# ScalarE copies the transposed reciprocals ahead of the transposed exponentials of the same step

**Profile.** The page is one execution under the profiler, slowest core; times in us unless marked ns, Lnnn a source line. Parts: engine busy times, 40 slices in busy tenths (PEclk is TensorE's granted clock), DMA queues, the critical chain, the costliest instruction groups (busy, mean ns, idle before and its releaser), DMA issues.

```text
span 534.1 us, 10009 instructions
## 1 busy us (share of the span) xinstructions
PE 504.5 (94%) x3307; PEld 415.5 (78%) x3308; DVE 350.4 (66%) x859; ACT 277.8 (52%) x520; POOL 182.8 (34%) x235
## 2 busy tenths in 40 slices
PE   8989989998989999989999999978999999999993
PEld 5648968987968877667788788757888888888883
DVE  5976879447456345656677686647776677766660
ACT  2694543215223256656556555335676666676651
POOL 3027539983032023332212210202333333333332
PEclk9998999999999999999999999989999999999999
DMA  8999020000010049200000067620222221222211
GB/s 312 409 339 334 13 80 0 1 1 0 2 39 1 0 180 418 105 32 21 11 22 12 31 208 285 209 72 10 42 40 40 40 35 25 39 40 40 30 21 20
DMA packets 25813, 47.47 MB, mean 89 GB/s; under 512 B 2224, under 2 KB 21168, under 8 KB 25392
## 3 DMA queue, kind: packets, MB, share of 16 engines
q1 hardware_dynamic: 21408, 41.76, 22.2%
q0 software_dynamic: 4080, 5.15, 6.6%
q10 hardware_dynamic: 288, 0.08, 0.1%
HBM read 32.01 MB, written 14.98 MB: 88 GB/s over the span
## 4 chain that ended last, share of the span: by engine, by line
PE 84%; ACT 5%; DVE 5%; issue 2%; DMA 2%; POOL 1%; POOLq 0%; SPq 0%; ACTq 0%; DVEq 0%
PE ps L1843 16%; PE ps L1863 11%; PE ps L1625 8%; PE ps L1730 6%; PE ps L1715 6%; PE ps L1745 6%; PE ps L1688 4%; PE ps L1654 4%; PE ps L1766 3%; PE ps L1851 3%; PE ps L1520 3%; PE ps L1692 2%; PE ps L1709 1%; PE ps L1607 1%; PE ps L1831 1%
## 5 line engine op out<-in xcount | busy, mean ns | idle before, releaser
L1843 PE MATMUL ps<-split,xsT 128*128 128x512 f32 (+1 forms) x414 | 94.7, 382 | 1.0 <-DVE split L1424 1.0
L1843 PEld LDWEIGHTS ps<-split,xsT 128*128 128x128 f32 x414 | 75.8, 190 | 13.2 <-issue 1.2
L1424 DVE TENSOR_TENSOR split<-early,split 128x1408 fp32r<-128x1408 f32 x46 | 72.7, 1622 | 6.4 <-ACT split L888 6.0
L1863 PE MATMUL ps<-mid,work 128*128 x276 | 63.4, 379 | 0.8 <-ACT work L877 0.8
L888 ACT CAST split<-early 128x1408 fp32r x46 | 62.7, 1365 | 1.0 <-issue 1.0
L644 POOL TENSOR_TENSOR rstd<-mhalf 128x1 f32<-128x1 f32 x23 | 21.7, 944 | 120.6 <-ACT work L884 120.6
L1266 DVE TENSOR_REDUCE nmax<-ps 128x1 f32<-128x128 f32 (+7 forms) x64 | 45.4, 752 | 21.2 <-PE ps L1715 20.9
L1863 PEld LDWEIGHTS ps<-mid,work 128*128 128x128 f32 x276 | 52.0, 190 | 7.0 <-issue 1.0
L1406 DVE TENSOR_TENSOR work<-work,ps 128x704 f32<-128x704 f32 x23 | 20.4, 888 | 44.0 <-PE ps L1843 44.0
L873 ACT ACTIVATE work<-ps 128x704 f32<-128x704 f32 x22 | 16.8, 762 | 48.3 <-PE ps L1843 48.3
L645 POOL DMA_INDIRECT out<-work,slot_i x23 | 35.8, 1557 | 4.1 <-issue 1.4
(11 more groups left out here) (259 smaller groups left out, 1130.0 us busy)
## 6 DMA issues: line engine op xcount, KB each, us to landing
early<-m_w SPq DMA_DIRECT2D x16, 704.0 KB, 8.8
expert_in<-pad SPq DMA_DIRECT2D x8, 1040.0 KB, 12.3
mid<-m_w SPq DMA_DIRECT2D x8, 640.0 KB, 5.2
work<-expert_in SPq DMA_DIRECT2D x23, 130.0 KB, 2.9
early<-factors SPq DMA_DIRECT2D x1, 2048.0 KB, 12.0
early<-wq SPq DMA_DIRECT2D x1, 2048.0 KB, 16.2
mid<-f_w SPq DMA_DIRECT2D x1, 2048.0 KB, 20.9
rows<-x_in SPq DMA_DIRECT2D x4, 256.0 KB, 3.7
```

Source lines behind the costliest of these rows:

```text
L1424: V.tensor_tensor(lo, expert_w(e, w), hi.bitcast(F32), ALU.subtract).then_inc(s_wlo[w], 1)
L1843: last = mm(up_flat[:, c0:c1], xsT[px][b][:, k, :], split_w[pw][:, k, c0:c1], start=(k == 0 and px == pw), stop=(k == KD - 1 and px == 1))
L1863: last = mm(ps[:, 6, 0:D], eaT[:, b, c, :], we[:, c, :], start=(c == 0), stop=(c == IB - 1))
```

**Timings so far.**

- median of 3 runs: 534.78 us (534.36 to 536.84)
- profiled execution, its own time: 535.96 us
- its span in the trace: 534.1 us
- TensorE matmuls (PE), busy: 504.5 us, 94%
- VectorE (DVE), busy: 350.4 us, 66%
- ScalarE (ACT), busy: 277.8 us, 52%
- chain that ended last: PE, ACT, DVE: 84%, 5%, 5%

**Reference program.**

```
scores = jnp.einsum('bqgnh,bknh->bnqk', gq, k) / jnp.sqrt(jnp.float32(d_head))
scores = jnp.where(causal, IGNORE, scores)
pattern = jax.nn.softmax(scores, axis=-1)
z = jnp.einsum('bknh,bnqk->bqnh', v, pattern)
attn_out = jnp.einsum('bqnh,nhd->bqd', z, W_O)
```

**Patch.** In the loop of ScalarE over the steps, the copy of the transposed reciprocals of the tile before stands ahead of the copy of the transposed exponentials of the step's first head, where it stood behind it. The copy and its waits are the same, and so are all other engines' instructions.

```diff
             for m in range(STEPS + 6):
                 i, rel = divmod(m, PAIRS)
                 wide = 2 * m > WIDE
+                if rel == 2 and 1 <= i < TT:
+                    reciprocal_rows(i - 1)
                 if 1 <= m <= STEPS:
                     probs_feature_major(2 * m - 2)
-                if rel == 2 and 1 <= i < TT:
-                    reciprocal_rows(i - 1)
                 if m == STEPS + 1:
                     reciprocal_rows(TT - 1)
```

**Effect.** Slower: a run takes 0.66% more time than it did.

The kernel with the change takes 539.08 us (median of 13 runs, 537.38 to 541.47), the kernel before in the same series 535.73 us (13 runs, 534.13 to 536.84): a ratio of 1.0066, 95% interval 1.0052 to 1.0080. The change makes the kernel slower by 0.66%, or 3.5 us by that ratio (3.4 us between the two medians).

The account below looks back on a forecast made before the run. The prediction took TensorE's own stream of transposes and products to set the pace in the changed steps. +5.5 us (tiles 4 to 7) and -2.0 us (tiles 1 to 3) net +3.5 us on 534.8 us; forecast 538.1 us, range 535.8 to 539.9 us.

Parts of the forecast that it names:

- The loss: Step 2 of tiles 4 to 7: TensorE stands some 1.4 us a tile until ScalarE's copies end, +5.5 us over four tiles.
- Nothing downstream takes it back: Tiles 4 to 7: odd copy, exponentials and next step's scores hang on the same transposes, so the +5.5 us stays.
- The strongest other way: Tiles 4 to 7: the stall is taken back, only the three removed waits of tiles 1 to 3 count; about 532.7 us.
- The gain: Step 2 of tiles 1 to 3: most of the attended product's 0.82 us wait goes, about 0.7 us a tile, -2.0 us.
- The sum: Whole kernel: +5.5 us in four tiles and -2.0 us in three, net +3.5 us on 534.8 us.

**Why the prediction was right.**

**The result and its cause.** The kernel became slower by 0.66%, 3.5 us. The main cause: in tiles 4 to 7 ScalarE copies the transposed exponentials of the step's first (even) head only behind the reciprocals' copy, which cannot begin before TensorE has formed the step's scores and transposed the reciprocals. TensorE then stands until the even head's copy is through, because the transposes of the second (odd) head go to the same bank: 1.38 to 1.40 us in each of the four tiles, 5.55 us in all, against which tiles 1 to 3 gain 2.09 us. With the new order in those tiles alone the stretch from the first changed step to the last grew by 5.56 us. With the full change, but the reciprocals transposed ahead of the scores in those tiles, the new stalls were gone, and the kernel took 532.14 us against 535.71 us.

**The loss, forecast at 1.4 us a tile and 5.5 us in all: right.** Two copies of 0.59 us in series behind late transposes, instead of one that is over before, set it; in tile 6 the release came 1.18 us after the start of the first copy, where 1.1 to 1.2 us had been worked out. The two copies overlapped by 0.11 us, and TensorE started 0.11 us behind the second, so that twice 0.59 us came out all the same. That TensorE's write must wait for ScalarE's copy out of the bank is what the kernel's semaphores say here. The Trainium skill, "PSUM — Partial Sum Buffer", section "PSUM bank collisions raise a hardware error", says why a kernel has to guard it: TensorE's write and ScalarE's read of one bank in the same partitions may not overlap. The trace agrees as far as it goes, the transposes starting 0.11 us after the copy's end; no run here tried the two at once, or gave the odd head a bank of its own.

**Nothing downstream takes it back: right.** Each of the four tiles lost its 1.38 to 1.40 us, and the sum still stood at the last transposes of the attention. The strongest other way, the stall in tiles 4 to 7 absorbed and the kernel at 532.7 us, did not come about: with these tiles changed alone, all 5.56 us were still there at the last transposes.

**The gain, forecast at 0.7 us in each of tiles 1 to 3 and 2.0 us in all: right in its sum, 2.09 us, too even in its parts.** It was 0.49, 0.71 and 0.89 us. In tile 1 the transposes of exponentials that hide the reciprocals' copy are four and take 0.59 us together, and the product of exponentials and values still waited 0.33 us for that copy, where it had waited 0.82 us; in tile 3 they are eight and take 1.04 us, and no wait was left. The forecast was worked out from tile 1's wait alone; that the sum came right is partly luck, as tile 1 gave 0.2 us less than forecast and tile 3 0.2 us more. With the new order in tiles 1 to 3 alone the stretch became 2.08 us shorter.

**The sum: +3.5 us forecast, +3.46 us in the traces of the changed steps.** The forecast of 538.1 us started from 534.8 us, the median of three runs, and lies 0.2 us below its own sum of 538.3 us; the longer series had the kernel before at 535.7 us, which is most of why 539.08 us came out.

**What the runs leave open.** The two halves timed alone do not add up as well as their traces do: +4.0 us and -3.7 us in the medians, against +5.56 and -2.08 us in the timelines. The granted clock of TensorE differed between the sets of runs. Its mean was 0.990 over the 11 runs of the kernel before that stood beside the two halves, 0.994 with tiles 4 to 7 changed alone and 0.995 with tiles 1 to 3 changed alone; a run of the kernel before had a span of 532.1 us at 0.995 and one of 535.3 us at 0.986. Within each of the five kernels the span was shorter the higher the mean clock, by about 0.34 us for each 0.001: an estimate from the 40 runs that list both. Put on one clock by it, the mean spans differ from the kernel before by +3.4 us (the change), +5.5 us (the new order in tiles 4 to 7 alone), -2.5 us (in tiles 1 to 3 alone) and -3.4 us (the change with the reciprocals transposed ahead of the scores). The first three lie within 0.5 us of the traces' +3.46, +5.56 and -2.08 us; the fourth is 1.0 us beyond its trace's -2.43 us, and what makes that up is open. Why these kernels met a higher clock than the kernel before was not tried. So the 0.7% of the first tiles' half is partly the clock; by the traces, what the reordering itself gives there is 2.1 us, 0.4%.

**What to carry to other kernels.**

An engine that works in order should take first what is ready first: in this kernel, moving a copy ahead of another paid where the moved one's source is made earlier too, and cost where it is made later. Look, for each loop phase by itself, at the order in which the producer makes the two sources; here it is one way round in tiles 1 to 3 and the other in tiles 4 to 7, so the same swap gained 0.5 to 0.9 us and lost 1.4 us. Where the order is wanted all the same, move the producer with it: with the reciprocals transposed ahead of the scores the swap left no new stall.

**What the runs showed of the hardware that was not expected.**

The granted clock of TensorE falls in different places in executions of nearly the same program, and in places that the change cannot reach. Windows ahead of the attention and just behind it (window, its length, busy time of PE, PEld, DVE, ACT and POOL, then granted clock, DMA share and GB/s), before:

```profile
40.00:60.00 20.00, 19.76 (x119) 17.95 (x120) 14.41 (x48) 9.03 (x21) 15.80 (x21) 0.91 0.76 232
350.00:360.00 10.00, 7.24 (x35) 5.82 (x33) 4.86 (x10) 3.31 (x6) 0.00 (x0) 0.83 0.21 56
```

The change:

```profile
40.00:60.00 20.00, 19.76 (x119) 17.78 (x119) 14.38 (x48) 9.00 (x21) 15.41 (x21) 0.91 0.75 228
...
360.00:370.00 10.00, 8.38 (x31) 6.58 (x30) 4.53 (x7) 4.38 (x7) 0.00 (x0) 0.74 0.10 28
```

Tiles 1 to 3 changed alone:

```profile
40.00:60.00 20.00, 19.76 (x128) 18.10 (x128) 15.42 (x51) 10.56 (x25) 17.12 (x23) 1.00 0.75 228
350.00:360.00 10.00, 7.38 (x36) 5.90 (x37) 6.51 (x16) 4.79 (x8) 0.00 (x0) 1.00 0.12 31
```

In the first two executions it fell to 0.91 of full speed between 40 and 60 us, 140 us ahead of the first changed step, and again where the experts begin, to 0.83 before and, ten microseconds later, to 0.74 with the change; in the third it stayed at full speed in both places. The earlier fall begins behind a wait of 2.04 us for ScalarE: from 40 to 44 us the clock was 0.57 before and 0.62 with the change, and 1.00 in the third execution, which had the same wait. With the change it also fell to 0.86 and 0.80 between 150 and 160 us, where the kernel before had 1.00; the same products start 0.17 us later than before at 151.83 us, and 0.84 us have become of it by the first changed step. From the last transposes of reciprocals to the end it is 199.0 us before and 200.2 us with the change, but 197.1 to 197.3 us in the three further kernels, whose clock was 1.00 from 340 to 450 us. The 1.2 us between the first two are thus read as the clock's, and not the change's.

The Trainium skill, "TensorE: Matmul & The Clock Gate", section "Part 1: The HAM clock gate (the "warmup" mystery)", describes the full rate as one that activity earns and idleness loses. The falls at 40 us and, in the kernel before, at 350 to 360 us agree, as TensorE waits ahead of them, 2.04 us for ScalarE and 1.84 us for the first expert tile. The third execution waited 2.04 and 1.64 us in the same places, though, and kept its clock: idleness alone does not say whether it falls.
